# A two-layer attention and FFN kernel: first group's head stacks by TensorE, probabilities turned before they are weighed, one norm for two, shorter quantisers, and new order stamps

## What was changed

- In the first group, the stacks of q and k are no longer written to DRAM and read back. TensorE multiplies the three bf16 parts with selector matrices (`k_place`, `q_place`, four places each, two banks a place, six bf16 matmuls), and ScalarE and VectorE copy one bank each into the stacks. The selectors are built by VectorE in the second layer's probability buffers. The other groups keep the DRAM path.
- The first layer's probabilities are turned as they come from the exponentials. `group_prob` is turned once a group (`gp_turn`, `gp_copy`), and VectorE multiplies the turned probabilities, out of PSUM, with it. That one instruction takes the place of the weighing on GpSimd and VectorE and of ScalarE's copy. The reciprocals of the sums are applied at the end, to the attention's output: they are taken once a part (a part is one sequence in the first group and four in the others), spread to columns, turned by TensorE, copied by ScalarE and multiplied in by VectorE.
- The two norms ahead of the second layer's attention become one: with v the variance of x, the root is taken of v (1 + eps) + eps^2. `gamma` and `beta` are applied per partition after the transposition, in ScalarE's high copy and in one more VectorE instruction. `xb` moves from VectorE to GpSimd.
- The quantisers lose the clip at -128, and the factor 127 moves into the instruction of the lower bound, so two instructions fall away in each.
- All stamps of all tables are new.

```diff
+PLACES = H // 4
+
+PLACED = (0, 2, 1, 3)
...
-ROUND = ((1, 0, ((-77.65, "w_high"), (-74.95, "bias"), (-74.06, "w_low"), (-73.627, "load_ffn"),
-         (-73.6, "first_rounds"), (-68.42, "bias_rows"), (-58.78, "bias_in"), (-41.42, "f_total"), (-30.12, "f_sums"),
-         (36.1, "ternary"), (179.85, "load_downs"),)), (ROUNDS, 9.535, ((22.63, "high"), (26.42, "low"),
-         (28.26, "keep"),)),)
+ROUND = ((1, 0, ((-89.78, "selectors"), (-80.742, "bias"), (-80.72, "norm_columns"), (-43.58, "load_ffn"),
+         (-43.13, "first_rounds"), (72.428, "w_high"), (80.3, "bias_rows"), (82.87, "bias_in"), (84.9, "w_low"),
+         (85.21, "f_sums"), (88.9, "f_total"), (90.238, "ternary"), (174.52, "load_downs"),)), (ROUNDS, 7.696,
+         ((47.54, "keep"), (65.263, "high"), (72.183, "low"),)),)
...
+        a_nm, a_sum, a_inv = sb("a_nm", [P, 4, HG]), sb("a_sum", [P, GB, H]), sb("a_inv", [P, GB, H, D0])
         a_p = [sb(f"a_p{i}", [P, HG, P]) for i in range(2)]
-        a_g = [sb(f"a_g{i}", [P, HG, P]) for i in range(2)]
+        gpT = sb("gpT", [P, GB, P])
         a_gT = [sb(f"a_gT{i}", [P, HG * P]) for i in range(2)]
         flat = lambda b: b[:, :, :].rearrange("p h n -> p (h n)")
...
+        a_scored, a_max, a_exp, a_pturned, a_gT_in, a_summed = (
+            event(n, UNITS0) for n in ("a_scored", "a_max", "a_exp", "a_pturned", "a_gT_in", "a_summed"))
+        a_inverse, a_spread, a_spread_in = (event(n, PARTS) for n in ("a_inverse", "a_spread", "a_spread_in"))
+        gp_turned, gp_copied = event("gp_turned"), event("gp_copied")
...
+        selectors = [[flat(b_p[2 * n + part // 2]).bitcast(BF16)[:, part % 2 * 4 * P:(part % 2 + 1) * 4 * P] for part in range(3)]
+                     for n in range(2)]
+        stacks = (q_st, k_st)
...
 
             def a(g, s, k=0):
                 more = g + 1 < NG
-                if s == "k_go":
+                if s == "k_go" and g:
                     parts_go(g, 1, k_out)
-                elif s == "k_come":
+                elif s == "k_come" and g:
                     stacked_come(g, 1, k_out)
-                elif s == "q_go":
+                elif s == "q_go" and g:
                     parts_go(g, 0, q_out)
-                elif s == "q_come":
+                elif s == "q_come" and g:
                     stacked_come(g, 0, q_out)
                 elif s == "next_inputs" and more:
...
+                        for n in range(2):
+                            for arrived in (place_in_act[n], place_in_dve[n]):
+                                pe.wait_ge(arrived.sem, arrived.at(g, PLACES if u else PLACES // 2))
 
                     for _ in range(IDLE_PRODUCTS[g]):
...
+                    pe.wait_ge(a_exp.sem, a_exp.at(g, u + 1))
+                    a_pturned.on(turn(dst, a_p[u % 2]))
                 else:
                     pe.wait_ge(a_gT_in.sem, a_gT_in.at(g, u + 1))
...
+                elif s in ("k_place", "q_place"):
+                    n = s == "k_place"
+                    if k == 0:
+                        split = (a_q_split, a_k_split)[n]
+                        pe.wait_ge(split.sem, split.at(g))
+                        pe.wait_ge(sel_made, 1)
+                    for side in range(2):
+                        free("first", g, s, 2 * k + side)
+                    for part in range(3):
+                        for side in range(2):
+                            rows = of(side, 64)
+                            last = mm(bank_a(g, s, 2 * k + side)[:, :], selectors[n][part][rows, of(PLACED[k])],
+                                      qk_3[n][rows, part, :], start=part == 0, stop=part == 2)
+                    placed[n].on(last)
+                elif s == "gp_turn":
+                    free("first", g, "gpT")
+                    pe.wait_ge(gp_in.sem, gp_in.at(g, 16))
+                    gp_turned.on(turn(bank_a(g, "gpT"), gp))
+                elif s == "spread":
+                    free("first", g, "inv", k)
+                    pe.wait_ge(a_inverse.sem, a_inverse.at(g, k + 1))
+                    for j in in_part(g, k):
+                        last = nc.tensor.transpose(bank_a(g, "inv", k)[:, of(j)],
+                                                   a_inv[:, j, :, :].rearrange("p h d -> p (h d)"), ident[:, :])
+                    a_spread.on(last)
                 elif s == "wo":
                     free("first", g, "wo", k)
...
-
-                    made, count = weighted(g, u - 2)
-                    act.wait_ge(made.sem, count)
-                exponential(g, bank_a(g, "S", u), u, a_max, a_exp, a_p[u % 2], a_nm[:, u % 4, :], a_sum[:, u % 4, :])
+                if g or u >= 2:
+
+                    act.wait_ge(a_pturned.sem, a_pturned.at(g, u - 1))
+                if g and u == 0:
+                    act.wait_ge(a_inverse.sem, a_inverse.at(g - 1, PARTS[g - 1]))
+                i = u % NHG
+                exponential(g, bank_a(g, "S", u), u, a_max, a_exp, a_p[u % 2], a_nm[:, u % 4, :],
...
+                elif s in ("k_place_in", "q_place_in"):
+                    n = s == "k_place_in"
+                    act.wait_ge(placed[n].sem, placed[n].at(g, k + 1))
+                    place_in_act[n].on(nc.scalar.copy(stacks[n][:, PLACED[k], :], bank_a(g, s[:-3], 2 * k)[:, :]))
+                elif s == "gp_copy":
+                    act.wait_ge(gp_turned.sem, gp_turned.at(g))
+                    if g:
+                        act.wait_ge(a_gT_in.sem, a_gT_in.at(g - 1, UNITS0))
+                    gp_copied.on(nc.scalar.copy(flat(gpT), bank_a(g, "gpT")[:, :]))
+                elif s == "spread_in":
+                    act.wait_ge(a_spread.sem, a_spread.at(g, k + 1))
                     if g:
...
-                    b_hi.on(nc.scalar.copy(b_t[0][:, columns_of(g, k)], bank_b(g, "xT", k)[:, columns_of(g, k)]))
+                    if g == 0 and k == 0:
+                        act.wait_ge(columns_made, 1)
+                    b_hi.on(nc.scalar.activation(b_t[0][:, columns_of(g, k)], bank_b(g, "xT", k)[:, columns_of(g, k)], ACT.Identity,
...
+                    if g == 0 and k == 0:
+                        pool.wait_ge(bo1_made, 3)
+                    if g:
+                        pool.wait_ge(b_x3.sem, b_x3.at(g - 1))
+                    pool.wait_ge(a_out.sem, a_out.at(g, part(g, k).stop))
+                    some = part(g, k)
+                    per_tile = bo1_g[:, :].unsqueeze(1).to_broadcast([P, GB // PARTS[g], P])
+                    b_xb.on(nc.gpsimd.tensor_tensor(xb[:, some, :], x2[:, some, :], per_tile, ALU.add))
                 elif s == "x3_root":
...
+                last = v.memset(p[:, :, :], 0.0)
+            then(last)
             dve.wait_ge(consts_in, 16 * N_CONSTANTS)
...
+
+            def selector_rows():
+
+                fold = a_sum[:, :, :].rearrange("p j h -> p (j h)")
+                then(tt(fold, ident[:, 0:64], ident[:, 64:P], ALU.add))
+                one = fold.rearrange("p (m q) -> p m q", m=PLACES)
+                for n, parts in enumerate((Q_PARTS, K_PARTS)):
+                    for part in range(3):
+                        terms = [c for c in range(TERMS) if parts[c] == part]
+                        some = slice(terms[0], terms[-1] + 1, terms[1] - terms[0])
+                        dst = selectors[n][part].rearrange("p (m q c) -> p m q c", m=PLACES, c=TERMS)
+                        last = v.tensor_copy(dst[:, :, :, some], one.unsqueeze(3).to_broadcast([P, PLACES, 16, len(terms)]))
...
+
+            def turned_in_a(g, u):
+
+                wait(g, a_pturned, u + 1)
+                if u == 0:
+                    wait(g, gp_copied)
                 if g or u >= 2:
-                    wait(g, a_gturned, u - 1)
-                wait(g, a_inverse, u + 1)
-                for n in range(HG):
-                    last = stt(a_g[u % 2][:, n, :], a_p[u % 2][:, n, :], a_sum[:, u % 4, n:n + 1], gp[:, u // NHG, :],
-                               ALU.mult, ALU.mult)
-                a_odd.on(last)
+                    wait(g, a_summed, u - 1)
+                j = u // NHG
+                a_gT_in.on(tt(tiles(a_gT[u % 2][:, :]), tiles(bank_a(g, "T", u)[:, :]),
+                              gpT[:, j:j + 1, :].to_broadcast([P, HG, P]), ALU.mult))
 
...
-                    inverse_a(g, k)
-                elif s == "product" and k % 2:
-                    weigh(g, k)
+                    some = part(g, k)
+                    wait(g, a_exp, some.stop * NHG)
+                    if g:
+                        wait(g - 1, a_spread, PARTS[g - 1])
+                    then(v.reciprocal(a_sum[:, some, :], a_sum[:, some, :]))
+                    a_inverse.on(v.tensor_copy(a_inv[:, some, :, :], spread(a_sum[:, some, :], D0)))
+                elif s == "gather":
+                    wait(g, a_summed, part(g, k).stop * NHG)
+                    wait(g, a_spread_in, k + 1)
+                    some = columns_of(g, k)
...
                 elif s == "quantise":
```

(80 more changed lines are left out.)

266 lines of the change are left out of this document (116 added, 150 removed), and 30 rows, old and new, of tables (CHUNK, SECOND_STARTS).

## The program it belongs to

```python
# layer 0: attention, 16 heads of 8 features; q from LN(x), k and v from ctx
q, k, v = LN(x) @ wq + bq, ctx @ wk + bk, ctx @ wv + bv
attn = softmax(q k^T / sqrt(8) + (1 - mask) * -1e9) * group_prob   # group_prob: 16 x 128 x 128, same for all heads
x = x + (attn @ v) @ wo + bo
# layer 0: gated FFN (512 wide) with quantised activations and ternary weights
act_quant(x): s = 127 / max(max|x| over features, 1e-5); clip(round(x * s), -128, 127) / s
x = x + bitlinear(silu(bitlinear(LN(x), w_gate)) * bitlinear(LN(x), w_up), w_down)
# layer 1: attention, 16 heads of 64 features, no mask; its own layer norm comes on top of LN
xn = LN(LN(x)) * gamma + beta
x = x + ((softmax(xn wq (ctx wk)^T / 8) @ (ctx wv)) @ w_out + b_out) * tanh(gate)
# layer 1: mixture of 8 experts (256 wide), the two best per token
x = x + sum over experts of combine[e] * (silu(n @ w_gate[e]) * (n @ w_up[e])) @ w_down[e],  n = LN(x)
```

## Where the time went without the edit

| what | before |
|---|---|
| time, median of 3 runs | 718.98 us (718.15 to 720.59) |
| time of the profiled execution | 716.73 us |
| its span | 714.8 us |
| mean granted TensorE clock | 0.909 of full |
| PE busy | 559.8 us (78%) |
| VectorE (DVE) busy | 468.6 us (66%) |
| ScalarE (ACT) busy | 388.4 us (54%) |
| GpSimd (POOL) busy | 248.5 us (35%) |
| DMA engines, hardware queue | 34.4% of 16 engines' span |
| chain that ended last | PE 43%, DVE 25%, ACT 10%, issue 7%, POOL 6%, DMA 6% |

### One profiled run, no edit

One profiled execution on the slowest core, in us unless ns is written; L12 is line 12 of the kernel. 1 busy time (PEld: TensorE's weight loads), 2 busy tenths in 40 slices (PEclk: granted clock), 3 DMA queues, 4 the chain that ended last, 5 costly groups with the idle time before them and its releaser, 6 DMA issues.

```text
span 714.8 us, 13027 instructions
## 1 busy us (share of the span) xinstructions
PE 559.8 (78%) x4219; PEld 410.8 (57%) x4232; DVE 468.6 (66%) x1267; ACT 388.4 (54%) x1405; POOL 248.5 (35%) x225
## 2 busy tenths in 40 slices
PE   3067655689984779987887389998887689997887
PEld 2024333356763456755765256776666568887676
DVE  5558998565668877876446779676664674444544
ACT  2156643499972356665656156763777456563221
POOL 0033321244441245642322036552222134553064
PEclk9688966799997899999989679999999899999799
DMA  9774369310037424214360023232111033232262
GB/s 281 174 249 158 101 189 247 95 31 17 3 104 172 98 82 136 76 60 142 110 118 16 1 75 104 76 105 59 32 31 30 0 95 117 79 112 62 61 193 55
DMA packets 67954, 70.48 MB, mean 99 GB/s; under 512 B 3632, under 2 KB 50992, under 8 KB 67888
## 3 DMA queue, kind: packets, MB, share of 16 engines
q1 hardware_dynamic: 67600, 68.86, 34.4%
q10 hardware_dynamic: 288, 0.79, 0.4%
HBM read 53.84 MB, written 15.79 MB: 97 GB/s over the span
## 4 chain that ended last, share of the span: by engine, by line
PE 43%; DVE 25%; ACT 10%; issue 7%; POOL 6%; DMA 6%; DVEq 1%; SPq 1%; another core or an unknown queue 0%; POOLq 0%; ACTq 0%
PE bank L892 7%; PE bank L677 6%; PE bank L668 5%; PE bank L670 4%; PE bank L669 4%; ACT b_p L923 4%; PE bank L765 4%; ACT a_p L923 3%; POOL b_p L1059 3%; PE bank L784 3%; PE bank L794 2%; DMA w_slot<-chunks_in_parts 2%; PE bank L714 2%; DVE a_nm L1240 2%; PE bank L733 2%
## 5 line engine op out<-in xcount | busy, mean ns | idle before, releaser
L923 ACT ACTIVATE a_p<-bank,a_nm 128x128 f32<-128x128 f32 x256 | 91.0, 375 | 65.8 <-DVE a_nm L1240 65.3
L1059 POOL TENSOR_TENSOR b_p<-b_p,b_sum 128x512 f32<-128x512 f32 x64 | 66.3, 1042 | 161.9 <-DVE b_sum L1218 161.8
L1080 POOL TENSOR_TENSOR work<-work 128x512 f32<-128x512 f32 x64 | 82.3, 1293 | 98.4 <-DMA work<-combine_rows 50.5
L923 ACT ACTIVATE b_p<-bank,b_nm 128x128 f32<-128x128 f32 x256 | 90.6, 388 | 30.7 <-DVE b_nm L1244 30.6
L668 PE MATMUL bank<-b_t_hi,w_slot 128*128 128x512 f32 x160 | 75.8, 473 | 7.5 <-ACT b_p L923 4.1
L892 PE MATMUL bank<-downs,work 128*128 128x128 f32 x512 | 69.9, 280 | 3.1 <-POOL work L1080 3.1
L892 PEld LDWEIGHTS bank<-downs,work 128*128 128x128 f32 x512 | 63.6, 191 | 10.8 <-POOL work L1080 4.8
L1244 DVE TENSOR_REDUCE b_nm<-bank 128x4 f32<-128x512 f32 x64 | 42.0, 687 | 42.3 <-PE bank L765 41.7
L1240 DVE TENSOR_REDUCE a_nm<-bank 128x4 f32<-128x512 f32 x64 | 43.6, 681 | 35.5 <-PE bank L714 35.4
L1065 POOL TENSOR_TENSOR a_p<-a_p,a_sum 128x512 f32<-128x512 f32 x32 | 33.3, 1040 | 96.2 <-DVE a_sum L1218 87.8
L670 PE MATMUL bank<-b_t_hi,w_slot 128*128 128x512 f32 x160 | 65.5, 409 | 0.0
(11 more groups left out here) (193 smaller groups left out, 1227.8 us busy)
## 6 DMA issues: line engine op xcount, KB each, us to landing
w_slot<-chunks_in_parts SPq DMA_DIRECT2D x96, 256.0 KB, 4.8
work<-combine_rows SPq DMA_DIRECT2D x32, 256.0 KB, 5.4
chunks_in_parts<-w_slot SPq DMA_DIRECT2D x8, 768.0 KB, 4.4
k_st<-k_stacked SPq DMA_DIRECT2D x8, 512.0 KB, 6.9
q_st<-q_stacked SPq DMA_DIRECT2D x8, 512.0 KB, 7.1
qk<-chunks_dram SPq DMA_DIRECT2D x8, 384.0 KB, 6.7
k_stacked<-k SPq DMA_DIRECT2D x8, 384.0 KB, 3.3
q_stacked<-q SPq DMA_DIRECT2D x8, 384.0 KB, 4.5
```

Of the source, the lines that this page charges most:

```text
L923: last = nc.scalar.activation(p[:, n, :], src[:, of(n)], ACT.Exp, bias=nm[:, n:n + 1], accum_out=total[:, n:n + 1])
L1059: b_shared.on(nc.gpsimd.tensor_tensor(p[:, :, :], p[:, :, :], spread(b_sum[:, h % 4, :], P), ALU.mult))
L1080: b_mixed.on(nc.gpsimd.tensor_tensor(hf[n % 4], hf[n % 4], c_b[e % 2], ALU.mult))
```

## Expected

The q stacks' DRAM trip, then VectorE in the first group, were taken to bound the front, with PE setting most of the pace later. Savings of 10 + 12 + 7 = 29 us off 719 gave 690 us, range 675 to 708.

## Timing with the edit

| what | before | after |
|---|---|---|
| time, median of 4 runs | 719.79 us (718.15 to 721.55) | 672.64 us (668.25 to 677.05) |
| span of the profiled execution | 714.8 us | 666.5 us |
| mean granted TensorE clock | 0.909 | 0.928 |
| PE busy | 559.8 us | 564.8 us |
| VectorE busy | 468.6 us | 448.8 us |

A forecast was written before the change was run, and what follows sets the result against it.

The forecast's parts named there:

- The start: Front of the kernel: the q stacks' DRAM round trip, about 15 us, gives way to 5 us of selector work, saving 10 us.
- The term for VectorE: VectorE, which bounds the first group: 30 to 35 us less work overall, nearly half there, counted as 12 us of time.
- the last term: Chains of a unit (no GpSimd step, no second hop) and of the three later norms: shorter, an estimated 7 us gained.
- The opposite risk: Above all later groups: new order puts a PE or VectorE step ahead of late data, giving 725 us; slower had chance 0.04.

## Looking back

### Why the prediction was right in direction and too small in size

The kernel went from 719.79 to 672.64 us; the forecast was 690 us, with 675 to 708 as its range.

**The start was right.** The forecast took 15 us of DRAM trip out, put 5 us of selector matmuls and copies in, and counted 10 us. The first scores came 12.2 us earlier (39.03 to 26.83 us), with 5.6 us between the end of the q split and the scores. With the trip put back alone the kernel took 682.97 us, 10.3 us more.

**The term for VectorE, 12 us in the first group for 30 to 35 us less work, was too large.** VectorE's busy time fell 19.8 us. The sum left out that VectorE builds the selectors and copies half of the stacks out of PSUM: with the DRAM trip put back it was busy 9.9 us less (438.9 against 448.8 us). The 11.2 us of reciprocals did not vanish either: reciprocals, spreading and the product at the end take 7.9 us. The product out of PSUM took 43.9 us for 42.7 us of weighing, as forecast. When the second group's row maxima began, 14.0 us had been won, 12.2 of them by the start, so about 2 us are left of the 12, the moves of the new order included. On the other side, the forecast gave VectorE's work in the later groups nothing for itself; with the two instructions put back in each quantiser, in all groups, VectorE had 12.8 us more and the kernel took 678.28 us, 5.6 us more.

**The step that failed is the last term, 7 us for the shorter chains of units and of the later norms, together with the new order, which the forecast counted as a risk and gave no gain.** Behind the start of the second group's maxima the kernel after won 34.3 us. Three results show what stands in the place of the 7 us:

- With the norm in two passes again, VectorE had 14.7 us more to do and the kernel took 702.6 us, 30 us more. One group's second root waited on GpSimd behind an expert product, VectorE idled 3.2 us for it, and the other layer's maxima, exponentials and scores stood behind, so that PE waited 8.3 us. The norms alone are worth more in the new order than the whole term.
- The waits of PE for two things of the second layer whose instructions the change leaves alone, the product that GpSimd makes with the probabilities and the normed tiles ahead of the experts, fell from 14.6 and 12.8 us to 9.5 and 7.3 us. In three kernels with instructions of the change in the old order they stayed at 14.1 to 15.4 and 11.5 to 12.8 us. Counted from the kernel with all the instructions (14.1 and 11.5 us), 8.8 us come with the order.
- With all instructions of the change in the old order, the new steps set in by hand, the kernel took 755.45 us, against 672.64 us in the new order.

How sensitive such an order is to one more step shows where one GpSimd instruction of 1.04 us was put between the exponentials and the turn of each of the 64 units, with GpSimd's other steps set behind the VectorE steps that they follow. That kernel took 758.7 us, 86 us more, and PE waited 66.9 us for these hops, which from 300 to 330 us stood behind the other layer's products. It does not price the GpSimd step that the change removed: in the kernel before, PE waited 4.9 us for GpSimd's weighing.

TensorE's clock goes along with the waits. In the kernel with two norms PE was busy 577.3 us for the same matmuls that took 564.8 us, at a mean granted clock of 0.908 and not 0.928, so 12.5 of the 27.9 us by which its span was longer are slower work and not waits. The Trainium skill, "TensorE: Matmul & The Clock Gate", section "What's actually happening", has the clock follow how busy PE has been of late. The rows of the kernel after agree in direction: in the first 150 us the mean is 0.83 with PE busy 110 us, and from 150 to 660 us it is 0.96 with PE busy 453 of 510 us.

**The main cause of the measured gain is that PE waits 53.3 us less (155.0 to 101.7 us of idle time, with 5.0 us more busy time), because chains that crossed from engine to engine became shorter and the order was made anew to fit them.** Of the 53.3 us, 12.9 are the wait for the first group's stacks, 7.5 the wait for the normed tiles of the second layer's attention (9.3 to 1.8 us), and 10.6 the two waits that come mostly with the order; the rest is spread over many smaller ones. No part carries the gain alone. The selectors, the one norm and the short quantisers, put into the kernel before in its old order, gave 13.0 us (719.15 to 706.17 us). The remaining 33.5 us, from 706.2 to 672.6, came with turning first and the new order together. Turning first in the old order loses: in that order the row maxima of the first group took 71 us instead of 49, because a turn now holds the exponentials' buffer and stood too late among the scores. Moving those turns alone gave back 8 us (747.35 us).

**What stays open.** The 33.5 us are not split between turning and the order: turning without the new order loses, and the new order with the probabilities weighed first was not run. So it is not shown that turning first gains anything by itself. In the old order the places of the new steps were chosen by hand, so 755 us, and 747 us with the earlier turns, are upper bounds for what that order can give, not its best. The 30 us of the norm hold in the new order; in the old one, three parts together gave 13 us, so the figure is partly the misfit of an order made for one norm. The place of the weight fillers at the start costs 3.6 us in the median, within the scatter.

**The opposite risk did not come.** The forecast's way to a slower time was a step put ahead of late data, 725 us. It came about in kernels whose instructions and order were not made for each other (747, 755 and 759 us), but not in the kernel as changed.

### What to carry to other kernels

Where two independent stages share in-order engines, price a step on the chain by the waits that stand behind it on every engine it touches: here a second norm pass of 14.7 us on VectorE cost 30 us. And do not judge a shortened chain in the old order alone: the same instructions took 755 us in the old order, with their new steps set in by hand, and 673 us in the new one, so the order and the instructions are one change. Work that fills a wait comes onto the path when the wait goes: the fillers behind the removed DRAM trip kept the first maxima at 35.6 us until they were moved, though the move by itself was worth 3.6 us of time, within the scatter.

### What was not expected of the hardware

- VectorE's `b_n` instruction with two scalars, 128x128, takes 0.34 us in the median. In a kernel with two norms, four of them took 3.01 us while GpSimd ran two 128x512 products, from 408.43 to 410.91 us: the first two took 1.28 and 1.30 us, each about as long as the GpSimd product beside it, and the last two, behind the products, 0.33 us each. The Trainium skill, "SBUF — State Buffer", section "Who interferes with whom", has VectorE in its two-port modes and GpSimd share a port pair that the one that issues first holds for its whole instruction. The rows agree: GpSimd's product began first, at 408.43 against 408.50 us, GpSimd's two took their usual 1.26 us, and the wait fell on VectorE.
- A GpSimd root over 128x4 elements takes 1.01 us, nearly as long as its product over 128x512 (1.26 us), so a small step put on GpSimd for VectorE's sake adds about a us to the chain.
- The selector matmuls of 64 rows and 512 columns took 0.627 us in the median for k and 0.376 us for q. While k's ran, from 18 to 22 us, PE was busy nearly all the time and the granted clock was 0.50, the lower level of 1.2 GHz, until it rose between 21 and 22 us (a mean of 0.64); while q's ran, from 22 to 26 us, it was 1.00, the upper level of 2.4 GHz.
